# A mixture-of-experts block: first expert matrices loaded at its beginning, clearings on GpSimd, ties first in the rank chain, all sorted rows kept without a ring

### Which function is being tuned?

```python
probs = softmax(layernorm(x) @ Wg)                # 8192 tokens, 8 experts
_, top_idx = top_k(probs.T, 1024)                 # each expert takes 1024 tokens, first come at a tie
sel[e, top_idx[e]] = True
masked = where(sel, probs.T, -inf)
tok2exp = where(sel.any(0), argmax(masked, 0), argmax(probs.T, 0))
weights = probs[token, tok2exp]
for e in range(8):
    out += where(tok2exp == e, weights, 0)[:, None] * (gelu(xt @ W1[e]) @ W2[e])   # 128 -> 256 -> 128
x + out
```

### What does the change do?

It loads w1 at the block's beginning, and all engines wait for it with the tables; w2 is waited for only ahead of the first second product. The clearings go to GpSimd. After the search, ties are taken first and the tokens above the threshold after them; fewer first products stand ahead of the hot product and more behind it. `hot` is written as bfloat16 at once; the exclusive sums come from `notbefore`, and slots are counted in rows instead of tiles. The sorted rows all have a place, in the memory of `hd`, and are loaded in six pieces. Groups of dense tiles get a general form; here they remain three groups of four tiles.

```diff
+CHUNKS = (0, 2, 6, 14, 29, 44, NT)
...
+        row = hd[:, :, :, :].rearrange("p e f n -> p (e f n)")[:, 0:NT * ROW].rearrange("p (t n) -> p t n", n=ROW)
...
+            sp.dma_start(w1[:, :, :], a["w1"]).then_inc(tables, 16)
+
             sp.wait_ge(probs_done, 1)
             move_probs(sp, range(0, E, 2))
-            sp.dma_start(w1[:, :, :], a["w1"]).then_inc(w_loaded, 16)
             sp.dma_start(w2[:, :, :, :], a["w2"]).then_inc(w_loaded, 16)
-            sp.wait_ge(tables, 16 * 4)
...
+            sp.wait_ge(tables, 16 * 5)
...
             sp.wait_ge(scattered, 16 * SORTED)
-            for n in range(0, NT, 2):
-                c, tiles = n % RING, min(2, NT - n)
-                for i in range(c, c + tiles):
-                    wait(sp, out_scattered[i], 16 * (n // RING))
-                sp.dma_start(row[:, c:c + tiles, :], m.sorted[P * n:P * (n + tiles), :].rearrange("(t p) n -> p t n", p=P))\
-                    .then_inc(pair_loaded[c // 2], 16)
...
+            for i in range(len(CHUNKS) - 1):
+                chunk = slice(CHUNKS[i], CHUNKS[i + 1])
+                sp.dma_start(row[:, chunk, :], m.sorted[P * chunk.start:P * chunk.stop, :].rearrange("(t p) n -> p t n", p=P))\
+                    .then_inc(rows_loaded[i], 16)
...
-            pool.wait_ge(tables, 16 * 4)
+            nc.gpsimd.memset(carry[:, :, :], 1.0).then_inc(bases_found, 1)
+            nc.gpsimd.memset(carryu[:, :, :], 1.0).then_inc(bases_found, 1)
+            nc.gpsimd.memset(carryt[:, :, :], 1.0).then_inc(bases_found, 1)
...
+            nc.gpsimd.memset(key[:, :, :], -1.0).then_inc(bases_found, 1)
+            pool.wait_ge(tables, 16 * 5)
...
-            pe.wait_ge(tables, 16 * 4)
+            pe.wait_ge(tables, 16 * 5)
...
-            pe.wait_ge(w_loaded, 32)
...
-            first_products(range(IN_SEARCH, IN_SEARCH + 1))
             pe.wait_ge(counts_ready, ROUNDS + 1)
-            nc.tensor.matmul(ps_c[:, 0, 0:E], m.ones[:, :], cnt[:, :], start=True, stop=True).then_inc(counted, 1)
-            first_products(range(IN_SEARCH + 1, IN_SEARCH + 2))
-
-            pe.wait_ge(counts_ready, ROUNDS + 2)
             rows = tierow[:, :, :].rearrange("p e h -> p (e h)")
             nc.tensor.matmul(ps_c[:, 0, :], m.beforeb[:, :], rows, start=True, stop=True)
             nc.tensor.matmul(ps_c[:, 1, :], m.onesb[:, :], rows, start=True, stop=True).then_inc(counted, 1)
-            first_products(range(IN_SEARCH + 2, 2 * HELD - 2))
+            pe.wait_ge(counts_ready, ROUNDS + 2)
+            nc.tensor.matmul(ps_above[:, 0:E], m.ones[:, :], cnt[:, :], start=True, stop=True).then_inc(counted, 1)
+            first_products(range(IN_SEARCH, 2 * E))
 
             pe.wait_ge(hot_ready, 1)
-            nc.tensor.matmul(ps_w[:, :, :], m.beforeb[:, :], hotb[:, :, :], start=True, stop=True).then_inc(counted_hot, 1)
-            nc.tensor.matmul(ps_s[:, :, :], m.onesb[:, :], hotb[:, :, :], start=True, stop=True).then_inc(counted_hot, 1)
-
-            first_products(range(2 * HELD - 2, 2 * HELD))
...
+            nc.tensor.matmul(ps_s[:, :, :], m.onesb[:, :], hotb[:, :, 0:SORTED], start=True, stop=True).then_inc(counted_hot, 1)
+            nc.tensor.matmul(ps_w[:, :, :], notbefore[:, :], hotb[:, :, 0:SORTED], start=True, stop=True).then_inc(counted_hot, 1)
+
+            first_products(range(2 * E, 2 * HELD))
...
-            for ones_but_first in (carry, carryu, carryt):
-                then(nc.vector.memset(ones_but_first[:, :, :], 1.0))
-                then(nc.vector.memset(ones_but_first[:, :, 0:1], 0.0))
-            then(nc.vector.memset(ones8[:, :], 1.0))
-            then(nc.vector.memset(key[:, :, :], -1.0))
-            dve.wait_ge(tables, 16 * 4)
+            dve.wait_ge(tables, 16 * 5)
+            then(nc.vector.tensor_tensor(notbefore[:, :], m.beforeb[:, :], m.onesb[:, :], ALU.subtract))
...
-            then(nc.vector.tensor_tensor(above[:, :, :], pr[:, :, :], per_expert(thr), ALU.is_gt))
-            nc.vector.tensor_reduce(cnt[:, :], above[:, :, :], AX.X, ALU.add).then_inc(counts_ready, 1)
-            dve.wait_ge(counted, ROUNDS + 1)
-            then(nc.vector.tensor_scalar(want[:, :], ps_c[:, 0, 0:E], -1.0, float(CAP), ALU.mult, ALU.add))
             then(nc.vector.tensor_tensor(tie[:, :, :], pr[:, :, :], per_expert(thr), ALU.is_equal))
...
-            dve.wait_ge(counted, ROUNDS + 2)
+            then(nc.vector.tensor_tensor(above[:, :, :], pr[:, :, :], per_expert(thr), ALU.is_gt))
+            nc.vector.tensor_reduce(cnt[:, :], above[:, :, :], AX.X, ALU.add).then_inc(counts_ready, 1)
+            dve.wait_ge(counted, ROUNDS + 1)
...
+            dve.wait_ge(counted, ROUNDS + 2)
+            then(nc.vector.tensor_scalar(want[:, :], ps_above[:, 0:E], -1.0, float(CAP), ALU.mult, ALU.add))
...
-            then(nc.vector.scalar_tensor_tensor(out=hot[:, :, :].rearrange("p e t -> p t e"), in0=taken[:, :, :], scalar=1.0,
-                                                in1=hit[:, :, :], op0=ALU.is_equal, op1=ALU.mult))
-            nc.vector.tensor_copy(hotb[:, :, :], hot[:, :, 0:SORTED]).then_inc(hot_ready, 1)
+            nc.vector.scalar_tensor_tensor(out=hotb[:, :, :].rearrange("p e t -> p t e"), in0=taken[:, :, :], scalar=1.0,
+                                           in1=hit[:, :, :], op0=ALU.is_equal, op1=ALU.mult).then_inc(hot_ready, 1)
...
-            dve.wait_ge(counted_hot, 2)
+            dve.wait_ge(counted_hot, 1)
             flat = lambda t: t[:, :, :].rearrange("p e t -> p (e t)")
             then(nc.vector.tensor_tensor_scan(flat(upto), flat(carry), flat(ps_s), 0.0, ALU.mult, ALU.add))
-            then(nc.vector.tensor_tensor(within[:, :, :], upto[:, :, :], ps_s[:, :, :], ALU.subtract))
-            then(nc.vector.tensor_tensor(within[:, :, :], within[:, :, :], ps_w[:, :, :], ALU.add))
-
             then(nc.vector.tensor_scalar(usedi[:, :], upto[:, :, SORTED - 1], float(P - 1), None, ALU.add))
-            then(nc.vector.tensor_scalar(usedi[:, :], usedi[:, :], 7, None, ALU.arith_shift_right))
-            then(nc.vector.tensor_copy(used[:, :], usedi[:, :]))
-            then(nc.vector.tensor_tensor_scan(ends[:, :], ones8[:, :], used[:, :], 0.0, ALU.mult, ALU.add))
-            then(nc.vector.tensor_tensor(starts[:, :], ends[:, :], used[:, :], ALU.subtract))
-            then(nc.vector.tensor_scalar(starts[:, :], starts[:, :], float(P), None, ALU.mult))
+            then(nc.vector.tensor_scalar(usedi[:, :], usedi[:, :], -P, None, ALU.bitwise_and))
+            then(nc.vector.tensor_tensor_scan(ends[:, :], ones8[:, :], usedi[:, :], 0.0, ALU.mult, ALU.add))
+            then(nc.vector.tensor_tensor(starts[:, :], ends[:, :], usedi[:, :], ALU.subtract))
+            dve.wait_ge(counted_hot, 2)
+            then(nc.vector.tensor_tensor(within[:, :, :], upto[:, :, :], ps_w[:, :, :], ALU.add))
...
                 if n < NT:
-                    c = n % RING
-                    dve.wait_ge(pair_loaded[c // 2], 16 * (n // RING + 1))
+                    if n in CHUNKS:
+                        dve.wait_ge(rows_loaded[CHUNKS.index(n)], 16)
```

More of the change, by code:

```diff
@@ L28 @@
 CAP = B * T // E
-DENSE = 3
+DENSE = 12
 HELD = E + 4
-SORTED = TILES - UT * DENSE
+SORTED = TILES - DENSE
+GROUPS = [(n, UT) for n in range(DENSE % UT, DENSE, UT)] + [(0, DENSE % UT)][:DENSE % UT]
 NT = SORTED + E - 1
@@ L1059, in routing_and_experts @@
         y_ready, o_ready = s.sem("e_y_ready"), s.sem("e_o_ready")
-        pair_loaded = [s.sem(f"pair_loaded{i}") for i in range(RING // 2)]
+        rows_loaded = [s.sem(f"rows_loaded{i}") for i in range(len(CHUNKS) - 1)]
         dense_made, dense_taken, dense_y, dense_added, dense_stored = (s.sem("dense_" + n) for n in ("made", "taken", "y", "added", "stored"))
@@ L1065, in routing_and_experts @@
         ps_n = banks[1]
+        ps_above = banks[3]
         ps_w, ps_s = (banks[i][:, 0:E * SORTED].rearrange("p (e t) -> p e t", e=E) for i in (2, 3))
@@ L1072, in routing_and_experts @@
         w2 = s.sb("w2", [P, E, 2, D])
-        row = s.sb("row", [P, RING, ROW])
         xn = s.sb("e_xn", [P, 2, D])
@@ L1099, in routing_and_experts @@
         within = s.sb("within", [P, E, SORTED])
-        hot = s.sb("hot", [P, E, TILES])
-        hotb = s.sb("hotb", [P, E, SORTED], BF16)
+        hotb = s.sb("hotb", [P, E, TILES], BF16)
+        notbefore = s.sb("notbefore", [P, P], BF16)
         carry = s.sb("carry", [P, E, SORTED])
         upto = s.sb("upto", [P, E, SORTED])
-        xd = s.sb("xd", [P, DENSE, UT, D])
-        xtd = s.sb("xtd", [P, DENSE, UT * P])
+        xd = s.sb("xd", [P, DENSE, D])
+        xtd = s.sb("xtd", [P, DENSE * P])
         hd = s.sb("hd", [P, HELD, 2, UT * P])
-        od = s.sb("od", [P, DENSE, UT, D])
-        gates = s.sb("dense_gates", [P, E, DENSE * UT])
-        tb = [banks[i][:, :] for i in (4, 6, 7)]
+        row = hd[:, :, :, :].rearrange("p e f n -> p (e f n)")[:, 0:NT * ROW].rearrange("p (t n) -> p t n", n=ROW)
+        od = s.sb("od", [P, DENSE, D])
```

(152 more changed lines are left out.)

### Where does the old version spend its time?

One profiled execution on the slowest core, in us unless ns is written; L12 is line 12 of the kernel. 1 busy time (PEld: TensorE's weight loads), 2 busy tenths in 40 slices (PEclk: granted clock), 3 DMA queues, 4 the chain that ended last, 5 costly groups with the idle time before them and its releaser, 6 DMA issues. The chain is left out here.

```text
span 984.1 us, 21627 instructions
## 1 busy us (share of the span) xinstructions
PE 873.9 (89%) x7074; PEld 649.6 (66%) x7105; DVE 705.5 (72%) x1614; ACT 504.8 (51%) x962; POOL 390.4 (40%) x648
## 2 busy tenths in 40 slices
PE   4999999999999877899999999999963689978993
PEld 2667777776777655577777777777752336777883
DVE  4788888887888763688888878888835685355772
ACT  3655556555665334556666666656531653303441
POOL 5321123112220053466555444453311205774774
PEclk9999999999999988799999999999985579998997
DMA  5700000000000056100001000000002001122330
GB/s 134 179 23 12 11 11 11 21 11 11 11 0 1 1 104 102 43 23 12 23 28 37 21 21 21 21 11 1 1 1 90 13 0 34 64 77 79 105 101 24
DMA packets 45512, 36.77 MB, mean 37 GB/s; under 512 B 6774, under 2 KB 38907, under 8 KB 45200
## 3 DMA queue, kind: packets, MB, share of 16 engines
q1 hardware_dynamic: 41040, 28.86, 11.5%
q0 software_dynamic: 3552, 6.93, 2.1%
q10 hardware_dynamic: 864, 0.26, 0.1%
HBM read 19.88 MB, written 12.15 MB: 33 GB/s over the span
## 5 line engine op out<-in xcount | busy, mean ns | idle before, releaser
L929 DVE TENSOR_REDUCE self_mx<-self_sc 128x16 f32<-128x1024 f32 x64 | 78.3, 1224 | 30.6 <-PE self_sc L512 30.1
L820 ACT ACTIVATE cross_pts<-cross_pt 128x512 f32<-128x512 f32 x128 | 69.0, 589 | 48.9 <-PE cross_pt L527 48.8
L381 POOL TENSOR_SCALAR kx<-self_kt,gmask,bkg 128x512 f32<-128x512 f32 x32 | 24.3, 768 | 172.3 <-ACT self_kt L772 172.3
L820 ACT ACTIVATE self_pts<-self_pt 128x512 f32<-128x512 f32 x128 | 68.9, 590 | 42.8 <-PE self_pt L527 42.4
L929 DVE TENSOR_REDUCE cross_mx<-cross_sc 128x16 f32<-128x1024 f32 x64 | 78.4, 1224 | 12.2 <-PE cross_sc L512 8.3
L936 DVE TENSOR_TENSOR self_sh<-self_sc,self_mx 128x1024 f32<-128x1024 f32 x64 | 78.3, 1224 | 6.8
L936 DVE TENSOR_TENSOR cross_sh<-cross_sc,cross_mx 128x1024 f32<-128x1024 f32 x64 | 78.2, 1222 | 4.7
L527 PEld LDWEIGHTS cross_pt<-consts,cross_sh 128*128 128x128 f32 x512 | 58.0, 143 | 22.8 <-issue 22.8
L527 PE MATMUL cross_pt<-consts,cross_sh 128*128 128x128 f32 x512 | 68.0, 276 | 4.6 <-DVE cross_c L957 3.1
L757 ACT ACTIVATE qx<-cross_job,bqs 32x512 f32<-32x512 f32 x62 | 42.1, 679 | 57.7 <-PE cross_job L587 56.6
L1223 POOL DMA_INDIRECT out_dram<-orow,row x59 | 58.1, 985 | 29.2 <-DVE orow L1531 18.5
(11 more groups left out here) (286 smaller groups left out, 2049.0 us busy)
## 6 DMA issues: line engine op xcount, KB each, us to landing
self_xin<-x_tiles_dram SPq DMA_DIRECT2D x16, 256.0 KB, 2.6
cross_xin<-x_rows_dram SPq DMA_DIRECT2D x16, 256.0 KB, 2.8
ctxt<-ctx SPq DMA_DIRECT2D x62, 64.0 KB, 2.4
sorted_rows<-pad SPq DMA_DIRECT2D x1, 3894.0 KB, 19.3
row<-sorted_rows SPq DMA_DIRECT2D x29, 132.0 KB
cross_ct<-ctx_turned_dram SPq DMA_DIRECT2D x11, 256.0 KB, 2.6
w<-w_dram SPq DMA_DIRECT2D x2, 1024.0 KB, 6.1
early<-ctx_turned_dram SPq DMA_DIRECT2D x5, 256.0 KB, 6.3
```

The source lines that it names most:

```text
L381: nc.gpsimd.tensor_scalar(m.kx[:, fu, :, g, :], keys_of(f).rearrange("p (b k) -> p b k", b=UB), m.gmask[:, g:g + 1], m.bkg[:, n_att, g:g + ...
L820: nc.scalar.activation(pts[:, c % 2, jj, :, :], pt[:, jj, :, :], ACT.Exp).then_inc(exp_ready, 1)
L929: nc.vector.tensor_reduce(mx[:, c % 2, :], scores_of(c), AX.X, ALU.max).then_inc(max_ready, 1)
```

### How long did it take before?

| what | us |
|---|---|
| median of 3 runs (lowest, highest) | 987.77 (987.02, 990.07) |
| the profiled execution: its time, its span | 986.08, 984.1 |
| VectorE's eight clearings (carry, carryu, carryt, ones8, key) | 756.88 to 759.50 |
| w1, w2 issued on SyncE's queue | 756.48, 757.11 |
| last round's sum on TensorE ends | 793.47 |
| slots ready, first scatter of rows | 819.28, 820.18 |
| last scatter of rows issued | 884.87 |
| last store of the dense rows issued; first load of sorted rows | 880.45; 887.17 |

### What was predicted before the run?

One last-block chain was taken as the bound: search, rank chain, GpSimd row scatters, row load, output scatters. Savings of 3.3 + 2.6 + 0.9 - 0.4 = 6.4 us gave 981.4 us, range 978.8 to 984.4.

### What happened to the run time?

The edit hardly moved the run time (-0.29%).

The changed kernel takes 984.93 us (median of 20 runs, 981.55 to 988.71); the kernel before takes 987.62 us beside it. The ratio is 0.9971, with a 95% interval from 0.9957 to 0.9984: 1.6 to 4.2 us are saved, 2.7 by the medians. The prediction was 981.4 us, and 984.4 at most. The traced execution of the changed kernel took 982.97 us; that of the kernel before took 986.08 us, 1.5 us under its median; the changed kernel's is 2.0 us under its own.

The account below looks back on a forecast made before the run.

Parts of the forecast that it names:

- The start: First round of the threshold search: digits 1.5 us earlier and a sum that waits for no matrix, about 3.3 us saved.
- only the landing of the probabilities would be left: Ahead of the digits, with w1 earlier and the w2 wait and clearings moved: the landing remains, at about 758.5 us.
- The rank chain: VectorE's chain after the search: filled waits 1.0, cast gone 0.4, fewer steps 1.3, together put at 2.6 us saved.
- Ties first: In the rank chain, other work fills the 0.7 us wait before `want` and 0.4 us before the scan: 1.0 saved.
- the fewer steps: Rank chain: a 0.6 us pass over within, three 0.2 us steps and the second product's wait go: 1.3 us saved.
- three eight-column steps: In the rank chain, three steps on eight columns, 0.2 us each, go; part of the 1.3 us.
- the cast that goes: In the rank chain, the cast to hotb disappears, saving 0.4 us.
- The ring: Output scatters on GpSimd: dropping the ring of row places is worth 1 us at most, counted as 0.9.
- the reloads hide behind GpSimd already: At the output scatters, 75.71 us against 74.7 for regular steps: ring reloads already hidden, so 1 us at most.
- From the row load to the first output scatter: Between the load of the sorted rows and GpSimd's first output scatter; the forecast's sum has no term for it.
- The dense products: Six TensorE products of about 0.9 us move behind the hot product, eating the 6.7 us lead: 0.4 us charged.
- not 1.9: Rival: TensorE's clock falls, eight products take 1.9 us instead of 0.86, row load 8 us late, about 989.3; slower 0.04.

### Why the prediction missed

The main cause of the measured 2.7 us is a shorter way to the slots that the GpSimd scatters wait for: in the traced pair 2.72 us at the start of the search and 1.60 us in the rank chain. The main cause of the miss, against the 6.4 us forecast, is that loading w1 early delays the probabilities which the search itself waits for: over five traces the start saved 1.3 us on average and not 3.3.

The direction was right, and so was the path: search, rank chain, scatters, row load, output scatters. Point by point:

- **The start, forecast at 3.3 us.** The step that failed is that only the landing of the probabilities would be left, at about 758.5 us, which is 9.1 us after the block's beginning. That is where they land in the trace before, where no large load ran ahead of them. With w1 in flight the eight 32 KB moves, which land in 2.0 to 2.4 us before, took 2.4 to 6.0 us in five traces with w1 early and w2 issued right behind the moves, and VectorE's first operation on them, the digits, began 9.76 to 12.79 us after the block's beginning. In those five the first round's result came 12.35 to 15.39 us after the beginning, 13.84 on average, against 15.15 before: 1.3 us saved on average, 2.8 at best and nothing in the worst.

  With w1 loaded behind the moves, the moves landed in 2.0 to 2.4 us, the digits began at 8.87 us and the result came at 11.47 us, 3.68 us earlier than before; the kernel took 983.18 us against 984.83 for the changed kernel beside it. So the early load is a loss here; the gain at the start comes from the sum no longer waiting for the matrices (2.1 us in the trace before, from the last count at 762.17 to the sum at 764.25) and from the clearings on GpSimd (the digits began 10.59 us after the beginning before). With w1 early and w2 held back until the moves had landed, the moves took 2.8 to 3.6 us and the digits began at 9.95 us: w1 alone costs about 1 us. Landings of 4.5 to 6.0 us came only with w2 right behind, in three of the five traces; what w2 adds to them stays open.
- The Trainium skill, "DMA: Bandwidth & Descriptors", section "Queues, rings and completion order", says that the queues of SyncE and ScalarE each have one ring on each of the same 16 DMA engines. The traces agree: w1 sat on SyncE's queue, and the moves on ScalarE's became slower too (median 2.2 to 3.2 us, on SyncE's 2.0 to 3.0).
- **The rank chain, forecast at 2.6 us.** Ties first and the fewer steps did what was said, though only two of the three eight-column steps that the forecast struck out are gone. The mis-sized term is the cast that goes (0.4 us): the one-hot's write to bfloat16, with its elements scattered, took 2.44 us where the float32 write and the cast had taken 1.05 and 0.38. The chain saved 1.60 us. With float32 and the cast put back it took 22.59 us against 25.14 before, 2.55 us saved, and the kernel took 983.59 us.
- The Trainium skill, "SBUF — State Buffer", section "Door 1: The DMA port swizzle", says that an access pays when it crosses to a new 16-byte line. Both forms of the write step by 64 elements and so cross at every element; by that alone both would pay. They took 1.03 to 1.05 us in float32 and 2.44 to 2.46 in bfloat16; the measurement decides, and the type of the output matters here.
- **The ring, forecast at up to 1 us, counted as 0.9.** In the traced pair the term came out, 0.97 us, but the forecast's reason, that the reloads hide behind GpSimd already, did not hold there. Twice in the trace before, VectorE waited for a reload, 1.21 and 1.68 us, and GpSimd's next scatter started 0.30 and 0.57 us late. The step that failed is to charge this to every execution: with the ring put back alone in the changed kernel, the stretch from the first to the last output scatter took 74.83 us instead of 74.74, and no wait for a reload held a scatter up. That the forecast's 0.9 matches the pair is luck of that one trace.
- **From the row load to the first output scatter, put at nothing.** It took 9.31 us before and 9.40 to 9.91 us in the seven other traces, 0.4 us more on average, with the ring put back (9.60 us) as without. Why is open.
- **The dense products, charged with 0.4 us.** The slack was used up as forecast: 6.7 us of lead over the row load became 0.5. Nothing was lost, since the load stayed 2.29 us behind the last scatter, and with two products moved forward again the time stayed the same (984.66 us). TensorE's clock in the rank chain fell to 0.78 from 0.92, but the eight products behind the hot product took 7.32 us, 0.92 us each and not 1.9.

With these sizes the sum is 1.3 at the start and 1.6 in the chain, less 0.4 ahead of the first output scatter, plus 0.1 to 1.0 at the ring: 2.6 to 3.5 us, around the measured 2.7. That is an account and not a proof, as its side of the kernel before is one trace, 1.5 us under the median. One point stays open: the traced pair of blocks differs by 4.8 us. The changed kernel's trace caught a quick landing, the trace before two late reloads, and attention ended 1.9 us later in the changed kernel's. Attention ends at 749.4 us in the trace before, the earliest of eight, and at 749.8 to 752.4 in the seven others, with the same instructions there; whether the change delays it or it only wanders was not tried.

### What carries over to other kernels?

A load moved forward can delay whatever is in flight then; before moving it, look for a small transfer on the critical path in that stretch, and put the large load behind it unless somebody needs it sooner. Where a wait names two loads, split the wait first: that alone may give the gain. When two instructions are merged, cost the merged one by its own output type and layout, and take a gap for a regular cost only when a second trace shows it too.

### What did the hardware show that was not expected?

- The same VectorE operation, 128x512 elements written with a step of 64 elements, took 1.03 to 1.05 us with a float32 output and 2.44 us with a bfloat16 output, 2.44 to 2.46 in every trace with that form.
- A 32 KB move issued behind a 1 MB load, with another 1 MB load right behind it, took up to 6.0 us to land; with both loads behind it, 2.0 to 2.4 us. The spread of one landing moved the block by up to 3 us (229.87 to 232.85 us).
- VectorE's 1.68 us wait for a row load in the ring became a scatter that GpSimd started 0.57 us late, where most start 1.28 to 1.29 us apart.
